# Expert tiles in pairs, biases over 128 rows, and wider operands in attention's matmuls

## The chip, the cores and the metric

The kernel runs on one core of a Trainium2 chip. The metric is the device time of one execution in microseconds (us), lower is better. TensorE (PE, with its weight loads as PEld), VectorE (DVE), ScalarE (ACT), GpSimd (POOL) and SyncE (SP) each work through an instruction stream of their own and meet at semaphores.

## The reference

64 batches of 128 tokens with 256 features pass through gated cross attention and then a top-1 mixture of experts:

```python
x = x + tanh(g_xattn[0]) * attention(layernorm(x), ctx_768)   # 16 heads of 16, 128 keys of 192 features
x = x + tanh(g_ffn[0]) * ffn(layernorm(x))                    # 32 experts, hidden width 64

logits = x_flat @ router_w.T + router_b
routed_idx = argmax(logits)
h = relu(x_flat @ w1[e] + b1[e])
y = relu(h @ w2[e] + b2[e])         # e = routed_idx of the token
```

## The kernel before, in words

Float32 products are made of float16 halves: a value is split into a high part and a remainder ("hi" and "lo"), and a product is three matmuls (`THREE`), the weights scaled by `WS` = 8 so that the remainders stay in range.

**Attention.** The 64 batches go in 16 groups of four. `schedule` is a software pipeline over groups, written out by hand on each engine: while group g is in softmax, later groups are loaded, normed and projected, and earlier ones are normed again and routed. The operands of the scores lie stacked in `qstk` and `kstk`: each half of the 128 partitions holds `STACK` = 48 rows (three splits of 16 head dimensions). The scores for the maximum (L1078) take 48 rows; the transposed scores for the exponential (L1084) take 49, the last row carrying the negated maximum (`ms_row` times `mrow`). The two use different halves of the partitions and are issued in turns. The products with V (L1100) take 18 columns per head (`VW`) and put four heads at 32-partition steps of a bank. A finished group's rows are scattered to expert lists in DRAM by POOL (L569), which keeps rank counts in `run`.

**The start.** ACT scales the weights and takes their high parts, DVE the remainders (L783 to L798). After those stands DVE's layer norm of group 0 (L802), from which everything else in the pipeline follows: POOL's scale, TensorE's transposes, queries.

**Experts.** Up to 96 tiles of 128 tokens (`TILES`), each tile of one expert. Every list is padded to whole tiles: SP writes 128 empty rows behind each of 32 lists (`pad_rows`, L419): 8 before the first tiles, 24 behind the first eight tile loads, and only then goes on with tile 8, since all these DMAs are in SP's one order. A tile passes: load by SP into `gt` (8 buffers), norm on DVE (`normed`, L1002), two transposes (`moved`, L1290), high part on ACT (L744), remainder on DVE (L1008), six matmuls with `w1s` (`hidden`, through the helper at L1177), two ReLUs with bias `b1c` on ACT (L750, L752), remainder on DVE (L1014), one bias matmul over two rows (`ones16` with `b2s`, L1307) and two with `w2s` (L1308, L1309), ReLU on ACT (L759), gate and residual on DVE (`finish`, L1021, with a one-column copy of the row numbers, L1023), scatter to the output by POOL (L590, two for each carry at L463). The expert's number is read from `trow` into a register for four tiles at once (L283) on PE and ACT, and the addresses of the weights are worked out from it in registers. `tiles_schedule` runs the stages skewed by tiles: PE issues `moved(t)`, `hidden(t-1)`, `output(t-3)`.

## Time and profile before

| | us |
|---|---|
| median of 3 runs | 789.5 (787.95 to 791.53) |
| the profiled execution | 786.08 |
| its span, first to last instruction | 784.2 |
| granted TensorE clock, mean over the span | 0.926 of full |

The profile describes one execution. A busy figure is the time an engine spent in instructions; register work, waits and DMA issue are not in it. "Idle before, releaser" says what an engine waited for. A releaser named "issue" is time for which the profile shows no wait.

### The profile page before, as it was taken

The numbers are of one execution on the slowest core, as the hardware profiler recorded it, in microseconds if no ns is written. First come the engines' busy times: TensorE is split into PE (matmuls) and PEld (weight loads), VectorE is DVE, ScalarE is ACT, GpSimd is POOL, SyncE is SP. The second block draws the span as 40 slices with busy tenths as digits, with TensorE's granted clock in tenths as the row PEclk, the third lists the DMA queues.
The fourth block names the chain that finished last, engine by engine and source line by source line (L and its number), as shares of the span: only waits on it lengthen the run. The fifth ranks groups of instructions, "written<-read, shape, count | busy, mean of one in ns | idle before, by whom it ended". The sixth has DMA issues, their size and how long they took to land.

```text
span 784.2 us, 22770 instructions
## 1 busy us (share of the span) xinstructions
PE 618.7 (79%) x7430; PEld 378.2 (48%) x7430; DVE 574.8 (73%) x1575; ACT 468.3 (60%) x996; POOL 460.0 (59%) x690
## 2 busy tenths in 40 slices
PE   1656699999999999999999998788324788888881
PEld 0323354665655655655655655555212444444540
DVE  3324678798898898898898888776542688888882
ACT  4233457667667667666666666446013588878882
POOL 3455536568768768768768764255421366666664
PEclk9967899999999999999999999999655599999996
DMA  4399757657758658658658646101044454444430
GB/s 128 93 190 190 160 166 190 138 162 198 157 170 200 156 170 203 154 172 203 148 174 202 150 124 125 56 30 58 27 136 152 125 144 132 139 140 139 140 97 0
DMA packets 77867, 110.55 MB, mean 141 GB/s; under 512 B 11559, under 2 KB 64444, under 8 KB 74689
## 3 DMA queue, kind: packets, MB, share of 16 engines
q1 hardware_dynamic: 70080, 92.23, 47.0%
q0 software_dynamic: 7680, 16.93, 6.3%
q8 instruction: 64, 1.05, 0.6%
q14 instruction: 43, 0.34, 0.2%
HBM read 70.68 MB, written 42.27 MB: 144 GB/s over the span
## 4 chain that ended last, share of the span: by engine, by line
PE 40%; issue 18%; DVE 18%; POOL 13%; ACT 6%; DMA 2%; POOLq 1%; SPq 1%; ACTq 0%; DVEq 0%
PE M L1177 11%; POOL out L590 8%; PE AV L1100 6%; PE S L1078 6%; DVE mx L815 6%; PE M L1266 6%; DVE xt L844 4%; DVE ot L922 3%; PE ST L1177 2%; POOL carry_p L463 2%; PE S L1205 2%; DMA w2r<-w 2%; DVE st L886 2%; PE S L1249 1%; ACT pt L643 1%
## 5 line engine op out<-in xcount | busy, mean ns | idle before, releaser
L815 DVE TENSOR_REDUCE mx<-S 128x4 f32<-128x512 f32 x256 | 170.3, 683 | 24.8 <-PE S L1078 23.0
L643 ACT ACTIVATE pt<-ST 128x512 f32<-128x512 f32 x256 | 150.3, 603 | 33.5 <-PE ST L1084 32.5
L1078 PE MATMUL S<-kstk,qstk 48*128 48x128 f16 x1024 | 101.3, 221 | 18.8 <-DVE mx L815 15.8
L1100 PE MATMUL AV<-pt,v 128*18 128x128 f32 x2048 | 103.5, 280 | 5.5 <-ACT pt L643 5.5
L1084 PE MATMUL ST<-qstk,kstk 49*128 49x128 f16 x1024 | 101.0, 220 | 0.5 <-ACT pt L643 0.5
L1078 PEld LDWEIGHTS S<-kstk,qstk 48*128 48x128 f16 x1024 | 57.9, 95 | 82.9 <-issue 47.2
L463 POOL TENSOR_TENSOR carry_p<-zero_e 128x1 f32<-128x1 f32 x97 | 22.9, 236 | 111.4 <-DVE posi L837 54.9
L1177 PE MATMUL ST<-qs,w1s 128*128 128x128 f16 x576 | 67.2, 236 | 9.3 <-issue 4.7
L569 POOL DMA_INDIRECT expert_rows<-x,posi x64 | 63.3, 988 | 17.2 <-issue 17.2
L744 ACT CAST qs<-S 128x256 f16<-128x256 f32 x96 | 35.7, 371 | 60.2 <-PE S L1290 58.6
L1290 PE MATMUL S<-ident,yin 128*128 128x128 f32 x192 | 41.5, 302 | 33.5 <-DVE yin L1002 24.6
L1177 PEld LDWEIGHTS ST<-qs,w1s 128*128 x576 | 42.9, 102 | 38.4 <-issue 30.8
L590 POOL DMA_INDIRECT out<-xin,posn x48 | 49.0, 1021 | 18.4 <-issue 18.4
L1177 PE MATMUL M<-xt,wq_s 128*128 128x512 f16 x192 | 54.0, 426 | 7.4 <-DVE xt L844 7.4
L844 DVE TENSOR_TENSOR xt<-M,xt 128x512 f16<-128x512 f32 x64 | 43.3, 678 | 22.4 <-ACT xt L676 17.3
L1002 DVE TENSOR_SCALAR yin<-x 128x256 f32<-128x256 f32 x96 | 40.6, 422 | 25.3 <-DMA x<-expert_rows 25.1
L1084 PEld LDWEIGHTS ST<-qstk,kstk 49*128 49x128 f16 x1024 | 57.2, 94 | 3.4 <-issue 1.7
L590 POOL DMA_INDIRECT out<-xn,posn x48 | 48.4, 1009 | 17.4 <-issue 17.2
L1266 PE MATMUL M<-wo_s,xt 128*128 128x256 f16 x384 | 46.0, 278 | 10.9 <-DVE xt L844 10.9
L1100 PEld LDWEIGHTS AV<-pt,v 128*18 128x18 f32 x2048 | 35.7, 96 | 33.6 <-ACT pt L643 10.0
L681 ACT ACTIVATE qs<-M,bqk 128x512 f16<-128x512 f32 x32 | 22.0, 687 | 46.9 <-PE M L1177 46.9
L721 ACT CAST xt<-S 128x512 f16<-128x512 f32 x32 | 17.2, 589 | 53.9 <-PE S L1249 53.9
(182 smaller groups left out, 1497.9 us busy)
## 6 DMA issues: line engine op xcount, KB each, us to landing
x<-expert_rows SPq DMA_DIRECT2D x96, 130.0 KB, 2.1
xin<-x SPq DMA_DIRECT2D x16, 512.0 KB, 8.0
yin<-ctx_t SPq DMA_DIRECT2D x16, 512.0 KB, 7.9
q_image<-qs SPq DMA_DIRECT2D x64, 128.0 KB
k_image<-ks SPq DMA_DIRECT2D x64, 128.0 KB
qstk<-q_image SPq DMA_DIRECT2D x32, 256.0 KB, 5.3
kstk<-k_image SPq DMA_DIRECT2D x32, 256.0 KB, 7.7
xres<-x SPq DMA_DIRECT2D x16, 512.0 KB, 6.5
```

Source lines behind the costliest of these rows:

```text
L569: g_.indirect_dma_start(out=rows[:, :], out_offset=bass.IndirectOffsetOnAxis(ap=posi[:, b:b + 1], axis=0), in_=x2[:, r.par, b, :], in_offs ...
L590: g_.indirect_dma_start(out=out, out_offset=bass.IndirectOffsetOnAxis(ap=ido[:, m:m + 1], axis=0), in_=yo[m], in_offset=None, bounds_check ...
L643: a_.activation(pt[:, c % NPT, :], ST[c % 2][:], ACT.Exp, scale=0.25 / (WS * WS)).then_inc(s_["exp_done"], 1)
L815: v_.reduce_max(mx[:, b, CH * cc:CH * cc + CH], S[(c + 1) % 2][:].rearrange("p (h t) -> p h t", h=CH), X).then_inc(s_["s_max"], 1)
L844: v_.tensor_tensor(dst, src, hi, ALU.subtract).then_inc(s_[done], 1)
L1002: v_.tensor_scalar(gn[:, n % 2, :], gt[:, n, 0:D], gt[:, n, D:D + 1], gt[:, n, D + 1:D + 2], ALU.mult, ALU.add).then_inc(s_["f_norm"], 1)
L1078: last = t_.matmul(S[(c + 1) % 2][:, cols], qstk[row:row + STACK, n1.tri, hp, tok], kstk[row:row + STACK, n1.tri, hp, tok], start=True, st ...
L1084: last = t_.matmul(ST[c % 2][:, cols], kstk[row:row + STACK + 1, g.tri, hp, tok], qstk[row:row + STACK + 1, g.tri, hp, tok], start=True, s ...
L1100: last = t_.matmul(AV[b % 2][32 * i:32 * i + VW, cc * P:(cc + 1) * P], v[:, g.tri, h:h + VW], pt[:, c % NPT, i * P:(i + 1) * P], start=Tru ...
L1177: last = t_.matmul(bank, w, m, start=(n == 0), stop=(n == len(pairs) - 1))
L1266: last = t_.matmul(M[b // 2][:, (b % 2) * D:(b % 2) * D + D], at[:, i, t, tok], wo_s[:, j, t, :], start=(t == 0 and n == 0 and b % 2 == 0) ...
L1290: last = t_.transpose(S[n % 2][:, k * P:(k + 1) * P], gn[:, n % 2, k * P:(k + 1) * P], ident[:])
```

## The change

Five things. (1) In attention the score matmuls take 63 rows and 64 rows (`TOP` = 63) in place of 48 and 49: the rows between hold zeros, which four memsets of DVE write at the start (two on `kstk` behind the bank memsets, two on `qstk` behind the `wk` remainder; each 32 partitions x 3 x 8 x 512 float16), and the row of the maximum moves from 48 to 63. SP waits for them (`stk_zero`) before its first writes to each stack. (2) The products with V take 32 columns. (3) Both expert biases become matmuls over 128 rows: a table `b2hl` of bias rows, and a column of `pick16` that picks the expert's; `b1c` goes, and with it one of the two ReLUs. Now `hidden` has seven matmuls for each tile. (4) Expert tiles go in pairs: 512-wide instructions for two tiles on ACT and DVE, except for the norm, of which DVE does the even tile and ACT the odd one. (5) 16 tile buffers; all expert loops written out; of the padding writes ACT issues the second and third eight before it begins with tiles, SP the first eight, and the last eight behind its first eight tile loads.

```diff
+TOP = 63
-        b1c = sb("b1c", [P, E])
-        b2hl = sb("b2hl", [E, 2, D], F16)
+        b2hl = sb("b2hl", [P, 2, D], F16)
+        pick16 = sb("pick16", [P, E], F16)
...
 SP
+            sp.wait_ge(s_["stk_zero"], 2)
             for buf in range(3):
                 for t in range(KT):
-                    sp.dma_start(kstk[64 * t + STACK:64 * t + STACK + 1, buf, :, :],
+                    sp.dma_start(kstk[64 * t + TOP:64 * t + TOP + 1, buf, :, :],
...
+                    sp.wait_ge(s_["stk_zero"], 4)
                     wait(sp, q_out, a.count(64, 64))
...
-            for n in range(2):
-                sp.dma_start(b2s[n:n + 1, :], b2hl[:, n, :]).then_inc(s_["b2_rows"], 16)
...
+            def tiles_of(k):
+                for m in range(k * NG, k * NG + NG, NG // 2):
+                    first = load_row(sp, 1, m, NG // 2, PADS)
+                    for t in range(m, m + NG // 2):
+                        wait(sp, s_["f_out"], t // 2 + 1 - NT // 2)
+                        sp.dma_start(gt[t % NT // NG][:, t % NG, :], rows[bass.ds(first[t - m], P), :]
+                                     ).then_inc(t_in[t % NT], 16)
             tiles_of(0)
-            for k in range(1, E // PADS_AT):
-                pad_rows(k)
+            pad_rows(sp, 3)
...
 ACT
+            act.wait_ge(s_["p_rows"], 1)
+            act.wait_ge(pad_out, 16)
+            pad_rows(act, 1)
+            pad_rows(act, 2)
...
-                a_.activation(hs[:, n % 2, :], ST[n % 2][:, 0:P], ACT.Relu, bias=b1c[:, bass.ds(e, 1)],
-                              scale=1.0 / WS).then_inc(s_["f_hs"], 1)
-                a_.activation(hr[H:P, n % 2, :], ST[n % 2][H:P, 0:P], ACT.Relu, bias=b1c[H:P, bass.ds(e, 1)],
-                              scale=1.0 / WS).then_inc(s_["f_hr"], 1)
+                a_.activation(hs[:, i, :, :], ST[i][:, 0:2 * P].rearrange("p (u t) -> p u t", u=2), ACT.Relu
+                              ).then_inc(s_["f_hs"], 1)
+                for d, stage in ((1, normed), (0, moved_hi), (-1, hidden_hi), (-2, relu_out)):
...
 DVE
             v_.memset(AV[1][:], 0.0).then_inc(s_["av_set"], 1)
+            for t in range(2):
+                v_.memset(kstk[64 * t + 32:64 * t + 64, :, :, :], 0.0).then_inc(s_["stk_zero"], 1)
             dve.wait_ge(s_["w_hi"], 2)
             v_.tensor_tensor(wq_s[:, 1, :, :], wraw[:, 0:2, :], wq_s[:, 0, :, :], ALU.subtract).then_inc(s_["w_lo"], 1)
             v_.tensor_tensor(wk_s[:, 1, :, :], wraw[:, 2:4, :], wk_s[:, 0, :, :], ALU.subtract).then_inc(s_["w_lo"], 1)
+            for t in range(2):
+                v_.memset(qstk[64 * t + 32:64 * t + 64, :, :, :], 0.0).then_inc(s_["stk_zero"], 1)
             dve.wait_ge(s_["b2_hi"], 2)
-            v_.tensor_tensor(b2hl[:, 1, :], b2raw[:], b2hl[:, 0, :], ALU.subtract).then_inc(s_["b2_lo"], 1)
+            for n in (E, 3 * E):
+                v_.tensor_tensor(b2hl[n:n + E, :, :], b2raw[n:n + E, :, :], b2hl[n:n + E, :, :], ALU.subtract).then_inc(s_["b2_lo"], 1)
...
+                for d, stage in ((1, normed), (0, moved_lo), (-1, hidden_lo), (-2, finish)):
...
 PE
-                        last = t_.matmul(S[(c + 1) % 2][:, cols], qstk[row:row + STACK, n1.tri, hp, tok],
-                                         kstk[row:row + STACK, n1.tri, hp, tok], start=True, stop=True)
+                        last = t_.matmul(S[(c + 1) % 2][:, cols], qstk[row:row + TOP, n1.tri, hp, tok],
+                                         kstk[row:row + TOP, n1.tri, hp, tok], start=True, stop=True)
...
-                    last = t_.matmul(AV[b % 2][32 * i:32 * i + VW, cc * P:(cc + 1) * P], v[:, g.tri, h:h + VW],
+                    last = t_.matmul(AV[b % 2][32 * i:32 * i + 32, cc * P:(cc + 1) * P], v_all[:, h:h + 32],
...
+            def experts(j):
+                for u in range(2):
+                    t = 2 * j + u
+                    one[t] = pe.snap((words[t // PACK] >> (5 * (t % PACK))) & (E - 1))
+                    held[t] = pe.snap(one[t] * D)
...
+                for u in range(2):
+                    e = held[2 * j + u]
+                    bank = ST[i][:, u * P:(u + 1) * P]
+                    t_.matmul(bank, b2hl[:, 1, 0:P], pick16[:, bass.ds(one[2 * j + u], 1)].to_broadcast([P, P]), start=True, stop=False)
+                    for n in range(KT * 3):
+                        k, (w, x_) = n // 3, THREE[n % 3]
+                        last = t_.matmul(bank, w1s[:, w, bass.ds(e + k * P, P)], gx[:, i, x_, u, k, :],
+                                         start=False, stop=(n == KT * 3 - 1))
...
-                t_.matmul(bank, ones16[:], b2s[:, cols], start=True, stop=False)
+                    t_.matmul(bank, pick16[:, bass.ds(one[2 * j + u], 1)].to_broadcast([P, P]), b2hl[:, 0, :], start=True, stop=False)
...
+                if p0 is not None:
+                    if p0[0] % 4 == 0:
+                        for n, word in enumerate(load_row(pe, 0, p0[0] // 2, 2, E ** PACK - 1)):
+                            words[p0[0] // 2 + n] = word
+                    moved(p0)
+                    experts(p0[0])
+                if p1 is not None:
+                    hidden(p1)
+                if p2 is not None:
+                    output(p2)
```

## Rows read from the trace of the kernel before

**Rows 1.** Busy time and clock by stage: attention, then four stretches of the experts.
```profile
core 0: us, PE busy (x) PEld busy (x) DVE busy (x) ACT busy (x) POOL busy (x), PEclk, DMA share, GB/s
100.00:530.00 430.00, 392.91 (x5730) 248.58 (x5728) 360.58 (x909) 278.95 (x521) 278.99 (x416) 1.00 0.61 156
...
582.56:597.00 14.44, 12.84 (x73) 8.32 (x73) 8.63 (x26) 8.44 (x24) 2.08 (x3) 0.50 0.47 144
597.00:612.70 15.70, 0.25 (x2) 0.00 (x0) 0.17 (x1) 0.35 (x1) 0.21 (x1) 0.50 0.49 161
612.70:624.30 11.60, 11.22 (x63) 7.24 (x63) 9.28 (x32) 7.86 (x22) 6.32 (x9) 0.50 0.38 112
624.30:770.70 146.40, 125.94 (x922) 70.78 (x920) 129.01 (x424) 123.27 (x339) 97.98 (x128) 1.00 0.44 127
```

**Rows 2.** Waits, 582 to 625: us in total, times, longest.
```profile
DVE yin L1002 <- DMA x<-expert_rows: 23.0, 3, 16.5
```

**Rows 3.** Timeline of SP's DMA issues, 568 to 625: start, duration, line.
```profile
580.45 5.36 SPq L436 DMA_DIRECT2D x<-expert_rows  x8
587.37 21.38 SPq L419 DMA_DIRECT2D expert_rows<-pad  x24
```

**Rows 4.** Timeline of DVE, 0 to 19.
```profile
1.50 0.48 DVE L781 MEMSET AV<- 128x512 f32 x1
11.84 0.69 DVE L783 TENSOR_TENSOR wq_s<-xn,wq_s 128x512 f16<-128x512 f32 x1 [9.85 <-ACT wk_s L617]
...
17.51 0.69 DVE L798 TENSOR_TENSOR wo_s<-xres,wo_s 128x512 f16<-128x512 f32 x1 [1.25 <-ACT wo_s L637]
18.12 1.07 DVE L802 BATCH_NORM_STATS2 st<-xin 128x6 f32<-128x256 f32 x3
```

**Rows 5.** Timeline of POOL, 0 to 19: two memsets of 128 elements.
```profile
0.78 0.20 POOL L466 MEMSET ident<- 128x128 f32 x1 [0.29 <-POOLq L1362]
...
1.56 0.19 POOL L476 MEMSET hots<- 128x128 bf16 x1
```

**Rows 6.** Groups by form, 641 to 755: busy us, mean ns, idle before.
```profile
L1002 DVE TENSOR_SCALAR yin<-x 128x256 f32<-128x256 f32 x66 | 28.1, 426 | 1.7 <-DMA x<-expert_rows 1.6
L1008 DVE TENSOR_TENSOR qs<-S,qs 128x256 f16<-128x256 f32 x66 | 27.4, 415 | 0.2
...
L1021 DVE SCALAR_TENSOR_TENSOR xin<-xn,tg,x 128x256 f32<-128x256 f32 x34 | 16.5, 484 | 1.9
```

**Rows 7.** The costliest groups, whole span: the 512-wide remainder.
```profile
L844 DVE TENSOR_TENSOR xt<-M,xt 128x512 f16<-128x512 f32 x64 | 43.3, 678 | 22.4 <-ACT xt L676 17.3
```

**Rows 8.** Timeline of PE, 649 to 652.2: a tile at its own pace.
```profile
649.58 0.66 PE L1177 MATMUL ST<-qs,w1s 128*128 128x128 f16 x6
...
651.09 0.68 PE L1177 MATMUL ST<-qs,w1s 128*128 128x128 f16 x6
651.71 0.27 PE L1307 MATMUL AV<-qstk,ones 2*128 x1
651.91 0.28 PE L1308 MATMUL AV<-w2s,ks 128*128 x1
652.03 0.27 PE L1309 MATMUL AV<-w2s,ks 128*128 x1
```

**Rows 9.** Register instructions at L1177 on PE's queue, 641 to 755: ns.
```profile
L1177 PEldq FUSED_REGOPS  x265: 46/46/46, 641.0 to 754.9; - x133
L1177 PEldq ALU_OP  x115: 36/36/36, 642.4 to 754.5; - x115
```

**Rows 10.** Timeline, 540 to 625: 24 matmuls' weight loads at fixed addresses.
```profile
544.53 0.76 PEld L1177 LDWEIGHTS M<-rw_s,xt 128*128 128x128 f16 x24
```

**Rows 11.** Timeline of POOL, 719 to 785: its last pair of scatters.
```profile
773.09 0.21 POOL L463 TENSOR_TENSOR carry_p<-zero_e 128x1 f32<-128x1 f32 x1
...
774.77 0.97 POOL L590 DMA_INDIRECT out<-xn,posn  x1 [0.30 <-issue]
```

More of the change, by code:

```diff
@@ L59 @@
 NG = 8
-BODY = 24
+NT = 16
+PAIRS = TILES // 2
 NOBODY = 1 << 20
@@ L262, in build @@
         pads_done = [sem(f"pads_done{n}") for n in range(E // PADS_AT)]
-        t_in = [sem(f"t_in{n}") for n in range(NG)]
+        t_in = [sem(f"t_in{n}") for n in range(NT)]
         t_out = [sem(f"t_out{n}") for n in range(NG)]
@@ L279, in schedule, with pad_rows @@
                 step(Group(n))
+        def pad_rows(eng, k):
+            for e in range(PADS_AT * k, PADS_AT * k + PADS_AT, PADS_AT // 2):
+                ends = nc.values_load_multi_w_load_instructions(prow[0:1, e:e + PADS_AT // 2], engines=[eng.engine],
+                                                                min_val=0, max_val=PADS)[1]
+                for r in ends:
+                    eng.dma_start(rows[bass.ds(r, P), :], pad[:, :]).then_inc(pads_done[k], 16)
         def load_row(eng, row, first, n, top):
@@ L284, in load_row, with tiles_schedule, pairs @@
                                                             min_val=0, max_val=top)[1]
-        def tiles_schedule(eng, fstep, lead, experts=(), scale=1):
-            words, held = {}, {}
-            def tiles(t):
+        def tiles_schedule(fstep, lead):
+            def pairs(p):
                 def get(d):
-                    j = t + d
-                    if not 0 <= j < TILES:
-                        return None
-                    if d in experts and j not in held:
-                        held[j] = eng.snap(((words[j // PACK] >> (5 * (j % PACK))) & (E - 1)) * scale)
-                    return (j, j % NG, j // NG, held.get(j))
-                return get
-            for t in range(-lead, TILES + 4):
-                if experts and 0 <= t < TILES and t % PACK == 0:
-                    words[t // PACK] = load_row(eng, 0, t // PACK, 1, E ** PACK - 1)[0]
-                fstep(tiles(t))
+                    j = p + d
+                    return (j, j % 2, j % (NG // 2), j // (NG // 2)) if 0 <= j < PAIRS else None
+                return get
+            for p in range(-lead, PAIRS + 3):
+                fstep(pairs(p))
         @block.sync
@@ L757, in relu_out @@
+            def relu_out(p):
+                j, i, m, lap = p
                 act.wait_ge(s_["f_y"], j + 1)
                 wait(act, s_["f_out"], j + (-1))
-                a_.activation(yr[:, n % 2, :], AV[n % 2][:, 0:D], ACT.Relu, scale=1.0 / WS).then_inc(s_["f_yr"], 1)
+                a_.activation(yr[:, i, :, :], AV[i][:].rearrange("p (u n) -> p u n", u=2), ACT.Relu,
+                              scale=1.0 / (WS * WS)).then_inc(s_["f_yr"], 1)
             def fstep(at_):
-                for d, stage in ((0, moved_hi), (-2, hidden), (-4, relu_out)):
-                    t = at_(d)
-                    if t is not None:
-                        stage(t)
@@ L768, in _ @@
-            tiles_schedule(act, fstep, lead=0, experts=(-2,))
+                for d, stage in ((1, normed), (0, moved_hi), (-1, hidden_hi), (-2, relu_out)):
+                    p = at_(d)
+                    if p is not None:
+                        stage(p)
+            tiles_schedule(fstep, lead=1)
         @block.vector
@@ L1025, in fstep @@
             def fstep(at_):
-                for d, stage in ((1, normed), (0, moved_lo), (-2, hidden_lo), (-4, finish)):
-                    t = at_(d)
-                    if t is not None:
-                        stage(t)
-            tiles_schedule(dve, fstep, lead=1)
+                for d, stage in ((1, normed), (0, moved_lo), (-1, hidden_lo), (-2, finish)):
+                    p = at_(d)
+                    if p is not None:
+                        stage(p)
+            tiles_schedule(fstep, lead=1)
@@ L1311, in fstep @@
-            def fstep(at_):
-                t0, t1, t3 = at_(0), at_(-1), at_(-3)
-                if t0 is not None:
-                    moved(t0)
-                if t1 is not None:
-                    hidden(t1)
-                if t3 is not None:
-                    output(t3)
-            tiles_schedule(pe, fstep, lead=0, experts=(-1, -3), scale=D)
+                for u in range(2):
+                    cols = bass.ds(held[2 * j + u], D)
+                    bank = AV[i][:, u * D:(u + 1) * D]
+                    t_.matmul(bank, pick16[:, bass.ds(one[2 * j + u], 1)].to_broadcast([P, P]), b2hl[:, 0, :], start=True, stop=False)
+                    t_.matmul(bank, hs[:, i, u, :], w2s[:, 0, cols], start=False, stop=False)
+                    last = t_.matmul(bank, hs[:, i, u, :], w2s[:, 1, cols], start=False, stop=True)
```

185 lines of the change are left out of this document (91 added, 94 removed).

## The prediction, made before the result was known

> **What bounds the kernel now.** I read the busy time by stage first, then the waits and timelines of the two stages that the change touches most: the first 18 us and the experts.
>
> Attention runs from about 20 to 560 us, at the full clock (1.00, the 2.4 GHz level) from 100 to 530, with PE busy 393 of 430 us and DVE 361 [rows 1]. Both are close to full; neither clock nor a wait leaves much to win there.
>
> The experts take 582.6 to 770.7. The reader is to see four stretches [rows 1]. First eight tiles at half clock (0.50, 1.2 GHz). Then 15.7 us in which every engine is idle: DVE waits for a tile load [rows 2], and SP's timeline says why, 24 padding writes take 21.4 us of its queue ahead of tile 8 [rows 3]. Then 11.6 us more at half clock, and 146.4 us at full clock, where DVE is busy 129.0, PE 125.9, ACT 123.3. In 641 to 755 there are 66 norms in 114 us [rows 6]: 1.73 us for a tile, 3.45 for two.
>
> **The experts' pace, worked out.** DVE falls well off the path. For a pair it does one norm (0.426), one 512-wide remainder (0.678), a 256-wide one for the hidden layer (taken as L1008's 0.415), `finish` at double width (0.484 plus the 0.263 that 256 more elements cost between L1008 and L844) and one small copy: 2.3 to 2.4 us in place of 3.45 [rows 6, 7]. ACT loses a ReLU and gains an odd-tile norm of similar size, and its other instructions double in width for one fixed cost: under 2.4 as well. POOL keeps its two scatters and a carry for each pair; where nothing held it back, carry to end took 775.74 - 773.09 = 2.65 us [rows 11]. None of them is the next bound.
>
> PE is. Left to itself it needs 1.51 us for a tile now (649.58 to 651.09), so 3.0 for two [rows 8]. That is not matmul time. 24 weight loads and matmuls at fixed addresses are issued in 0.76 us, 0.03 each [rows 10], yet six with register addresses take 0.62 (651.09 to 651.71). Between them stand four register instructions (265 fused ones in 66 tiles, 4 a tile, the first ahead of the group, plus one for the next bias matmul), so (0.62 - 6 x 0.03)/4 = 0.11 us each [rows 8, 9], though a row shows only 46 ns of it. The change adds such work: for a pair it computes two further products (`held` apart from `one`) and two addresses into `pick16` for the new bias matmul, +4 x 0.11 = +0.44, and two more matmuls, +2 x 0.03 = +0.06. Waits now stand once for a pair: I count some 2.5 fewer and give each 0.1, -0.25. The pause between the 2-row bias matmul and the next is 0.20 against 0.12 between the two behind it (651.71, 651.91, 652.03) [rows 8]; with 128 rows I expect 0.12, so up to -0.16 a pair, half of it hidden behind register work: -0.08. Register loads of the expert words (two for eight tiles as before) and stray pauses keep what they cost now: between PE's own 3.0 and the real 3.45 lie 0.45, part of them DVE's; I keep 0.3. Sum: 3.0 + 0.44 + 0.06 - 0.25 - 0.08 + 0.3 = 3.47, no better than 3.45. Below, the bound is POOL's and DVE's, 2.8; above, the added 0.5 with none of the savings and all of the 0.45, 3.95, of which I take 3.7 as likely.
>
> The Trainium skill ("TensorEngine Tiling (Array Packing)", "Key Properties") says that a change of tiling mode drains TensorE; by that rule the 0.08 us lost beside the 2-row matmul is such a drain and the change ends it, 96 times. Counted in full that would be -8 us, in place of the -4 above.
>
> **The experts' stall and ends.** ACT is idle when the list ends are known, about 570, and issues 16 pads at about 0.89 us each, 24 in 21.38 [rows 3]: done by about 583, when the first tile has landed. SP's own pads share the DMA engines with them: first tile 1 to 2 us later, +1.5. SP then issues eight tiles (5.4 us), eight pads (7) and goes on with tile 8 at about 595, in time for the consumers, which with 16 buffers never wait for a slot. So the 15.7 us [rows 1] go: -15.7. With no pause in PE's work I take the clock to rise after about three pairs in place of seven pairs' worth of tiles; a tile at half clock takes 2.0 (583 to 597 for about seven), so four pairs x (4.0 - 3.45) = -2. The end: POOL is no longer a pair behind (last `finish` at 770.7, last scatter at 775.7; 2.7 then suffices), -2.3, and the coarser pipeline drains two pair steps in place of four tile steps, +2. Sum of the experts: -15.7 + 1.5 - 2 - 2.3 + 2 = -16.5, say -16, with the pace at +-0. Each 0.1 us in the pace of a pair moves it 4.6 us.
>
> **The start.** Four memsets of 3 x 8 x 512 = 12,288 float16 elements in each of 32 partitions. The trace has no float16 memset on DVE. The nearest row is DVE's float32 one: 0.48 us for 512, and the next began 0.54 after (0.96 to 1.50) [rows 4]: 1.05 ns an element, 13.0 us each. That is the upper end. POOL's 128 elements cost the same 0.2 us in float32 and bfloat16 [rows 5], so the type gave nothing there. Lower ends: two elements a cycle (float16 pairs written as one word), 6.5 us, and four, 3.2. I take 13.0.
>
> The Trainium skill speaks against the change here ("VectorE: DVE Perf Modes", "Zero memsets can be issued as uint32 (trn2)"): a memset takes one cycle per element whatever the dtype, unless a zero one is issued as uint32, which halves the elements. By it the cost is the full rate as written, or the half rate if the build repacks; no row of this trace shows either for DVE.
>
> What waits: DVE is idle from 2.0 to 11.84 [rows 4], so of the first two memsets (2.0 to 28.0) 9.8 us are covered. The `wq` and `wk` remainders follow (1.4), then 26.0 us more, then what stood between 13.1 and 18.12, of which DVE need only do its own 3 us since ACT is long ahead, plus a wider bias remainder and two small adds, +1. So L802 begins at about 59.4 in place of 18.12: +41.3. No work covers it: the norm of group 0 is behind it on DVE, POOL's scale, PE's transposes, all queries and the next loads (SP reloads `xin` when the norm is done) are behind that. SP's six row writes wait for the first two memsets, to 28, before it is needed again. The cost is 4M - 10.7 for a memset of M us above 4.9, and 2M - 0.9 below.
>
> **The rest.** Attention's matmuls issue the same count of instructions with the same 128 columns streamed; rows and stationary columns that were idle now work. Cost 0, bounded at 1% of PE's 393 us there [rows 1], 4 us either way: weight loads of 32 columns in place of 18 one way, some clock early in the pipeline the other. The two `b2s` row writes on SP disappear behind attention: 0.
>
> **Sum.** +41.3 - 16 = +25.3 on the profiled 786.1, 811.4. The profiled execution stood 3.4 below the median of the runs, so 814.8 there: 815.
>
> **The rivals.** (a) Half-rate memsets: for it, that zero pairs fit in a word; against it, POOL's bfloat16 row of full count [rows 5]. M = 6.5: +15.3 - 16 = -0.7, about 789. (b) The other side, faster: memsets at four a cycle, M = 3.2. Then they fit into DVE's idle 9.8 us almost (2M = 6.5) and the second two cost 6.5: +5.6 - 16 = -10.4, 779 to 780. The point from which the start no longer eats the experts' gain is 4M - 10.7 = 16, M = 6.7 us, 0.54 ns an element. (c) Full-rate memsets, but PE's register work overlaps better than I think, so POOL sets the pace at 2.8: 46 x 0.65 = 30 less, 785. For it, PE's rows show 46 ns where I charge 110; against it, the spacing in [rows 8]. (d) The padding does not leave the path, because ACT starts tiles late or the DMA engines are full: the 15.7 come back, 830. Against it, DMA is at 0.49 during the stall [rows 1]. It is inside the tail of the first case.
>
> **Chances.** My forecast 0.50, its own range 800 to 826 from a pace of 3.15 to 3.7; (a) 0.25, 778 to 802 (faster 0.08, same 0.08, slower 0.09); (b) 0.17 (faster 0.15, same 0.02); (c) 0.06 (0.04, 0.01, 0.01); (d) 0.02. Faster by over 0.5% 0.27, within 0.5% 0.11, slower 0.62; 0.5%, 4 us, is about what this kernel's runs can tell from no change. The range reaches down to the middle of (b), 779, and up to 825.
>
> **What would show it.** Four MEMSET rows of DVE on the stacks: 13 us each, or 6.5, or 3.2, and L802's start at 59, 33 or 24. In the experts: no idle stretch after tile 8 and no DVE wait for a load above 2 us; norms of pairs every 3.4 to 3.5 us with DVE near 70% busy and PE's wait "issue"; the carry of POOL waiting for DVE, not the reverse. Memsets under 6.7 us, or a pair pace under 3.1, would make the prediction wrong.

## The result, and the profile after

The changed kernel takes 764.9 us in the median of 10 runs (763.6 to 767.4), the kernel before 788.2 (785.1 to 791.8): a ratio of 0.971, 95% interval 0.969 to 0.973. I had predicted 815, in a range from 779 to 825. It is faster, where I gave slower the larger chance, and it lies below the range.

The profiled executions have spans of 784.2 and 760.4 us, 23.8 apart. Five moments that both traces show divide the difference. The first two are layer norm's first statistics (L802 before, L809 after) and the list of each expert's end (`prow`, L965 and L972). The others are the first norm of a tile in the experts, GpSimd's carry ahead of the fourth pair of scatters, and its 48th and last. The first two columns are the length of each part.

| part | before | after | difference | predicted |
|---|---|---|---|---|
| to layer norm's first statistics | 18.1 | 33.4 | +15.3 | +41.3 |
| attention, to the list of ends | 550.9 | 548.6 | -2.3 | 0 |
| to the experts' first norm | 13.6 | 17.6 | +4.0 | +1.5 |
| to the carry of the fourth pair | 39.3 | 24.1 | -15.2 | -17.7 |
| to the carry of the last pair | 151.2 | 125.6 | -25.6 | -0.3 with the drain and the last scatter |

The last scatter ends 2.65 us behind the last carry in both. So two parts are far off: the start by 26 us and the pace of the pairs by 25.

**The start.** VectorE's timeline of the kernel after, from 0 (start us, duration, engine, line, operation; idle time before it in brackets), where [rows 4] stood before:

```profile
3.35 5.18 DVE L781 MEMSET kstk<- 32x6144 uint32 x1 [1.33 <-issue]
9.86 5.18 DVE L781 MEMSET kstk<- 32x6144 uint32 x1 [1.34 <-issue]
15.07 0.69 DVE L783 TENSOR_TENSOR wq_s<-xn,wq_s 128x512 f16<-128x512 f32 x1
...
17.70 5.18 DVE L786 MEMSET qstk<- 32x6144 uint32 x1 [1.33 <-issue]
24.21 5.18 DVE L786 MEMSET qstk<- 32x6144 uint32 x1 [1.33 <-issue]
...
33.40 0.74 DVE L809 BATCH_NORM_STATS2 st<-xin 128x6 f32<-128x256 f32 x2
```

The reader is to see the type and the size: 6,144 elements of uint32, where the source writes 12,288 of float16. One occupies VectorE for 6.51 us (9.86 - 3.35, or 24.21 - 17.70). The row has 5.18 of that and calls the other 1.33 "issue", so only the spacing shows the cost. That is 1.06 ns a word, my rate of 1.05 for a float32 [rows 4], on half the elements.

**The experts.** The stages of the kernel after (us, busy times of PE, PEld, DVE, ACT, POOL, granted clock, DMA share, GB/s):

```profile
599.57:609.00 9.43, 8.04 (x62) 6.05 (x62) 5.08 (x10) 5.16 (x10) 0.00 (x0) 0.64 0.57 171
609.00:617.00 8.00, 3.51 (x25) 2.11 (x23) 2.73 (x8) 2.91 (x6) 2.20 (x3) 0.76 0.64 177
617.00:623.70 6.70, 6.60 (x59) 5.45 (x57) 5.14 (x12) 4.03 (x9) 4.42 (x6) 0.77 0.63 182
623.70:745.00 121.30, 109.17 (x1015) 82.70 (x1012) 94.94 (x210) 82.03 (x167) 95.26 (x128) 1.00 0.50 149
```

Against [rows 1] the idle stretch of 15.7 us is gone, but a thin one is left (609 to 617). In the last row PE is busy 90% of the time, where it was 86%, and VectorE 78% in place of 88%. The issues of padding writes and tile loads, from the whole timeline of 580 to 632, with [rows 3] before:

```profile
583.80 13.60 ACTq L290 DMA_DIRECT2D expert_rows<-pad  x16
583.97 6.81 SPq L290 DMA_DIRECT2D expert_rows<-pad  x8
596.66 5.37 SPq L430 DMA_DIRECT2D x<-expert_rows  x8
599.57 0.41 DVE L1009 TENSOR_SCALAR yin<-x 128x256 f32<-128x256 f32 x1 [10.28 <-DMA x<-expert_rows]
...
603.58 5.44 SPq L290 DMA_DIRECT2D expert_rows<-pad  x8
...
610.64 5.75 SPq L430 DMA_DIRECT2D v<-expert_rows  x8
```

SyncE issues tile 8 at 610.64, 14.0 us behind its first load; I had 14.5 (580.5 to about 595). But the engines use up the first eight tiles in less: VectorE has nothing left at 609. So a wait of 3.8 us for tile 8 remains of the stall (waits, 583 to 625; us in total, times, longest; before in [rows 2]):

```profile
DVE yin L1009 <- DMA v<-expert_rows: 3.8, 1, 3.8
```

**The pace.** TensorE's timeline of the kernel before once more, with the rows between the two hidden groups of [rows 8] (649.58 and 651.09), and then the kernel after:

```profile
650.22 0.26 PE L1307 MATMUL AV<-qstk,ones 2*128 x1
...
650.64 0.38 PE L1290 MATMUL S<-ident,yin 128*128 128x128 f32 x2
```

```profile
692.70 0.60 PE L1312 MATMUL S<-ident,yin 128*128 128x128 f32 x4
693.14 0.22 PE L1322 MATMUL ST<-pick,b2hl 128*128 x1
...
693.91 0.23 PE L1322 MATMUL ST<-pick,b2hl 128*128 x1
...
694.60 0.27 PE L1336 MATMUL AV<-b2hl,pick 128*128 128x256 f16 x1
...
694.94 0.27 PE L1336 MATMUL AV<-b2hl,pick 128*128 128x256 f16 x1
...
695.15 0.27 PE L1338 MATMUL AV<-w2s,ks 128*128 x1
696.35 0.30 PE L1312 MATMUL S<-ident,yin 128*128 128x128 f32 x1 [0.92 <-DVE qs L1015]
```

Read from start to start, a pair needed 2 x (0.45 transposes + 0.63 hidden + 0.42 output) = 3.0 before. It needs 0.44 + 1.46 + 0.66 = 2.56 after: from the start of four transposes to the next group is no longer than it was from the start of two, the hidden groups take 0.20 more than before, the output groups 0.18 less. The 0.92 in the last row comes at every fourth pair, where TensorE loads the next two words of expert numbers (the row names VectorE, whose work had long ended): 0.23 a pair. By GpSimd's carries the last 30 pairs take (749.30 - 663.61)/30 = 2.86 us each, and 3.43 in the kernel before; below, "pace" is this figure for each kernel.

Two pairs are a small sample. The means of all whole groups from 640 to 740, from the start of a group to the start of the next, give for a pair:

| us for a pair | before | after |
|---|---|---|
| transposes, to the hidden group | 0.97 | 0.48 |
| hidden groups, with the bias | 1.27 | 1.43 |
| output groups, with the bias, the waits and the loads of words behind them | 1.23 | 0.94 |
| sum | 3.47 | 2.85 |

The transposes themselves are not faster. Two of them are followed after 0.22 where nothing else stands between (run 15 below), 0.11 each, and so are the four here. Before, another 0.23 or more stood between two transposes and the hidden group, once a tile. TensorE's queue first waits there, for VectorE's remainder and for ScalarE's second ReLU of the tile before, and then runs register instructions that work out the weights' addresses. These are that ReLU and the first register instructions of the hidden group at 651.09, then those of the kernel after for the one at 693.14 (duration in ns; first and last start in us):

```profile
650.39 0.36 ACT L752 ACTIVATE yin<-ST,b1c 64x128 f32<-64x128 f32 x1
```

```profile
L1177 PEldq ALU_OP  x1: 36/36/36, 650.9 to 650.9; - x1
L1177 PEldq FUSED_REGOPS  x1: 46/46/46, 651.0 to 651.0; - x1
```

```profile
L1322 PEldq ALU_OP  x1: 36/36/36, 692.7 to 692.7; - x1
L1322 PEldq FUSED_REGOPS  x1: 42/42/42, 692.8 to 692.8; - x1
L1325 PEldq FUSED_REGOPS  x2: 46/46/46, 693.0 to 693.1; - x2
```

Before, the ReLU ends at 650.75, two register instructions follow, and only then the hidden group starts; it is like this, the wait over within 0.05 us of the end of that ReLU, in 40 of 58 tiles from 640 to 740, and in none of 35 pairs after. After, the queue is past its waits at 692.7, as the first transpose starts, four such instructions run while the four transposes do, and the bias matmul follows the last transpose at once. So a wait went, and with it register work came under cover. The two can't be told apart here, and no run isolates them.

All register instructions of the four lines that have them, 640 to 740 (duration in ns: least, median, most), for 70 tiles:

```profile
L1322 PEldq ALU_OP  x124: 36/36/36, 640.0 to 739.8; - x124
L1322 PEldq FUSED_REGOPS  x71: 42/42/47, 640.2 to 739.9; - x71
L1325 PEldq FUSED_REGOPS  x280: 46/46/51, 640.3 to 739.6; - x140
L1337 PEldq ALU_OP  x70: 32/34/36, 641.0 to 738.5; - x70
L1338 PEldq ALU_OP  x70: 32/32/32, 641.1 to 738.6; - x70
```

That is 615 for 70 tiles, 8.8 a tile. Before, L1177 had 268 and 117 for 67 tiles from 640 to 755 and L1307 to L1309 66 each, 8.7 a tile. I had counted four more for a pair; there are none more, since L1336 has no such row: its address is the one that the hidden layer's bias matmul has used already.

### The profile page after: what moved, and what is told of

It reads as the page before. It is cut to its first block, busy times and chain, and to the rows that moved or that the text cites. A ratio compares the mean times of both kernels' runs of the same rounds, so it can differ in the third digit from the quotient of the medians.

```text
span 760.4 us, 21600 instructions
## 1 busy us (share of the span) xinstructions
PE 596.8 (78%) x7526; PEld 393.8 (52%) x7526; DVE 558.6 (73%) x1342; ACT 423.9 (56%) x805; POOL 456.8 (60%) x690
## 3 DMA queue, kind: packets, MB, share of 16 engines
q8 instruction: 64, 1.05, 0.6%
## 4 chain that ended last, share of the span: by engine, by line
PE 54%; DVE 23%; issue 7%; ACT 6%; DMA 3%; SPq 3%; POOL 2%; POOLq 0%; ACTq 0%; DVEq 0%
PE M L1186 11%; PE AV L1109 7%; PE S L1087 7%; DVE mx L822 6%; PE M L1275 6%; PE ST L1325 6%; DVE xt L851 4%; DVE ot L929 3%; PE S L1312 2%; PE ST L1186 2%; PE S L1214 2%; PE ST L1322 2%; DMA w2r<-w 2%; DVE st L893 2%; PE S L1258 1%
## 5 line engine op out<-in xcount | busy, mean ns | idle before, releaser
L1087 PE MATMUL S<-kstk,qstk 63*128 63x128 f16 x1024 | 101.2, 221 | 17.2 <-DVE mx L822 15.3
L1109 PE MATMUL AV<-pt,v 128*32 128x128 f32 x2048 | 106.0, 285 | 5.1 <-ACT pt L631 4.8
L1093 PE MATMUL ST<-qstk,kstk 64*128 64x128 f16 x1024 | 101.0, 220 | 0.5 <-ACT pt L631 0.5
L1087 PEld LDWEIGHTS S<-kstk,qstk 63*128 63x128 f16 x1024 | 57.8, 95 | 79.5 <-issue 45.2
L1093 PEld LDWEIGHTS ST<-qstk,kstk 64*128 64x128 f16 x1024 | 57.2, 95 | 3.2 <-issue 1.8
L1109 PEld LDWEIGHTS AV<-pt,v 128*32 128x32 f32 x2048 | 41.4, 108 | 32.9 <-ACT pt L631 9.4
L576 POOL DMA_INDIRECT out<-xin,posn x48 | 48.3, 1007 | 12.4 <-issue 10.4
L490 POOL TENSOR_TENSOR ve<-mv,eps_c 128x4 f32<-128x4 f32 x32 | 6.6, 205 | 76.2 <-DVE mv L815 76.0
L1312 PE MATMUL S<-ident,yin 128*128 128x128 f32 x192 | 32.2, 291 | 25.4 <-DVE yin L1009 15.4
L1133 PE MATMUL M<-ident,xn 128*128 128x128 f32 x128 | 23.3, 315 | 34.7 <-POOL xn L564 34.7
L1275 PEld LDWEIGHTS M<-wo_s,xt 128*128 128x128 f16 x384 | 37.2, 99 | 19.6 <-issue 14.8
```

The lines of the kernel that those rows point to most:

```text
L576: g_.indirect_dma_start(out=out, out_offset=bass.IndirectOffsetOnAxis(ap=ido[:, m:m + 1], axis=0), in_=yo[m // 2][:, m % 2, :], in_offset= ...
L1087: last = t_.matmul(S[(c + 1) % 2][:, cols], qstk[row:row + TOP, n1.tri, hp, tok], kstk[row:row + TOP, n1.tri, hp, tok], start=True, stop=True)
L1093: last = t_.matmul(ST[c % 2][:, cols], kstk[row:row + TOP + 1, g.tri, hp, tok], qstk[row:row + TOP + 1, g.tri, hp, tok], start=True, stop= ...
L1109: last = t_.matmul(AV[b % 2][32 * i:32 * i + 32, cc * P:(cc + 1) * P], v_all[:, h:h + 32], pt[:, c % NPT, i * P:(i + 1) * P], start=True, ...
L1275: last = t_.matmul(M[b // 2][:, (b % 2) * D:(b % 2) * D + D], at[:, i, t, tok], wo_s[:, j, t, :], start=(t == 0 and n == 0 and b % 2 == 0) ...
L1312: last = t_.transpose(S[i][:, col:col + P], gn[:, i, u, k * P:(k + 1) * P], ident[:])
```

## The experiments

Each is the changed kernel (764.9 us) with one edit, unless it says otherwise; the kernel before ran beside all of them, with medians from 786.5 to 787.6.

**1 and 2. Where the start's 15 us come from.** The first drops the rows that need the memsets:

```diff
-TOP = 63
+TOP = STACK
-                v_.memset(kstk[64 * t + 32:64 * t + 64, :, :, :], 0.0).then_inc(s_["stk_zero"], 1)
-                v_.memset(qstk[64 * t + 32:64 * t + 64, :, :, :], 0.0).then_inc(s_["stk_zero"], 1)
```

> The changed kernel with scores over 48 and 49 rows again: no stack memsets, no waits for them; V stays at 32 columns. Theory A (the 63 rows do nothing for attention; the memsets are a pure cost at the start): layer norm starts 15.3 us earlier, of which attention had regained 2.3, so about 13 us less than the changed kernel: 752. Theory B (full rows help attention, by the clock or by fewer drains): attention's stretch grows by several us and less than 8 us is left of the gain, 757 or more.

The second changes the value of two memsets:

```diff
-                v_.memset(qstk[64 * t + 32:64 * t + 64, :, :, :], 0.0).then_inc(s_["stk_zero"], 1)
+                v_.memset(qstk[64 * t + 32:64 * t + 64, :, :, :], 1.0).then_inc(s_["stk_zero"], 1)
```

> The changed kernel with the two memsets of qstk writing 1.0 in place of 0.0 (those rows meet zeros in kstk). Theory A (a zero float16 memset is issued as half as many 32-bit words, one word a cycle; a non-zero one is not): these two take 13 us each in place of 6.5, the first layer norm starts 13 us later, 765 + 11 to 13 = 776 to 778. Theory B (any float16 memset runs at two elements a cycle): same rows, same time, 765.

The first took 755.8 us (ratio to before 0.963, 0.958 to 0.968), 9 less than the changed kernel for a start 13.8 earlier (19.6 in place of 33.4): between the two theories, some 5 us short of what the start gives. The second took 776.8 (0.987, 0.983 to 0.990), 12 more, and its rows on VectorE are those that I had predicted for all four:

```profile
18.98 10.30 DVE L786 MEMSET qstk<- 32x12288 f16 x1 [2.61 <-issue]
31.89 10.30 DVE L786 MEMSET qstk<- 32x12288 f16 x1 [2.62 <-issue]
```

31.89 - 18.98 = 12.91 us, against 13.0 predicted. So a float16 memset does run at one element a cycle; only the zero ones are issued as words. The Trainium skill ("VectorE: DVE Perf Modes", "Zero memsets can be issued as uint32 (trn2)") describes this form, and the two rows agree with it.

**3 and 4. Attention's part alone, and the padding alone,** both as edits to the kernel before.

> The kernel before with only the attention part of the change: memsets, 63 and 64 rows, V over 32 columns; experts as before. Theory A (start +15.3, attention regains about 2): 788 + 13 = 801, and the experts' stretch of 193 us unchanged. Theory B (the new rows and columns speed attention up by more, and what looked like regained time is theirs): under 797.

> The kernel before with only the padding writes moved: 8 on SP ahead of the first tiles, 16 on ScalarE, 8 on SP behind the first eight tiles; single tiles, eight slots, otherwise as before. Theory A (the stall of 15.7 us in the experts is SP's 24 padding writes ahead of tile 8): the stall shrinks to a few us, 788 - 12 = 776, down to 774 if the clock rises earlier as well. Theory B (ScalarE is now late with its own tiles, since it issues 16 writes at 0.85 us before its first, 13.6 us): the first tiles start about 3 us later and less than 9 us remains, 779 or more.

The core of the second:

```diff
-            for k in range(1, E // PADS_AT):
-                pad_rows(k)
+            pad_rows(sp, 3)
...
+            act.wait_ge(s_["p_rows"], 1)
+            act.wait_ge(pad_out, 16)
+            pad_rows(act, 1)
+            pad_rows(act, 2)
```

Attention's part alone made the kernel slower, 799.6 (1.015, 1.012 to 1.019), 12.8 more: by itself it doesn't pay for its memsets. The padding alone gave 778.6 (0.989, 0.984 to 0.993), 8 less, nearer to theory B: its first tile came 18.4 us behind the list of ends in place of 13.6, and from there to the last carry the experts took 11.8 less. To the carry of the fourth pair it was 17.0 less; 5.2 went back behind it, where the granted clock was 0.90 (from 640 on) in place of 0.99.

**5. Are full rows worth anything?** Memsets kept, matmuls over 48 and 49 rows.

> The changed kernel with its memsets and their waits, but scores over 48 rows and products over 49 as before. Theory A (the 63 and 64 rows are worth nothing in attention; the 4 us by which the kernel without memsets fell short of its 13.8 us earlier start are attention's own scatter): same as the changed kernel, 765 within 2. Theory B (the full rows are worth about 5 us in attention, through the clock or fewer changes of tile shape): 769 to 771.

771.1 us (0.980, 0.976 to 0.984), 6 more: theory B. Three further pairs of kernels give the same sign. Run 3 hardly does: its start came 13.7 later than in the kernel before and it took 12.8 more, which leaves 1 us for the full rows and V's 32 columns together. Those columns were never tested alone; in the profiles a product with V takes 280 ns in the mean before and 285 after.

**6, 7 and 8. Which engine sets the pace.**

```diff
+                carry(5)
+                carry(4)
                 carry(6).then_inc(s_["f_carry"], 1)
```

> The changed kernel with two more one-column adds on GpSimd ahead of each pair's two scatters (0.2 us each by their rows). Theory C (GpSimd's carry and two scatters set the pace of a pair, 2.85 us): each pair takes 0.3 to 0.4 longer, 46 pairs, 14 to 18 us: about 780. Theory D (TensorE still sets the pace, at 2.85, less than I had counted, and GpSimd is merely close to full): unchanged to +5, 765 to 770.

> The changed kernel with only the even tile of each pair scattered to the output; odd tiles are computed and left out. GpSimd's work per pair falls from 2.7 to 1.6 us. Theory C: the pace falls to TensorE's own, about 2.7 from the spacing of its transposes, 765 - 46 x 0.15 = 758 or less. Theory D: same pace of 2.85, and only the last scatter's 1.3 us go: 763 to 765.

> The changed kernel with TensorE loading four words of expert numbers for eight pairs at once, in place of two for four pairs. Its chain shows a gap of 0.92 to 0.98 us at each such load, every 11.5 us. Theory D (TensorE sets the pace, so its loads are on the path): six of twelve gaps go, 765 - 5 = 760. Theory C (GpSimd sets the pace): no change, 765.

With two more adds on GpSimd 777.8 (0.990, 0.986 to 0.993), pace 3.15. With one scatter in place of two 763.5 (0.970, 0.967 to 0.973), pace 2.84, and GpSimd now waits for VectorE ahead of most carries. With half as many loads of words 762.6 (0.968, 0.966 to 0.971), pace 2.79; one load of four words costs 1.3 to 1.4 where one of two costs 0.92 to 1.08, so a good part of the saving went back. Taking 1.1 us of work for each pair from GpSimd gave next to nothing, so GpSimd alone doesn't set the pace. Run 8's 2.3 us lie between the two theories, but all three kernels with four words (8, 17 and 18) have a pace of 2.76 to 2.79: TensorE's work is on the path, as theory D has it.

GpSimd stands at the same limit, though. In the changed kernel it waits for VectorE only 8 times between 664 and 750, 3.0 us in all, so its own work fills 2.76 of the 2.86. Its carry and two scatters repeat every 2.66 at the least, with the two adds every 2.93; with the adds no carry waits any more, GpSimd takes over, and the time comes near theory C's.

**9. The price of a register instruction.**

```diff
-                    held[t] = pe.snap(one[t] * D)
+                    high = pe.snap(one[t] * (2 * D))
+                    held[t] = pe.snap(((high >> 3) * 4) & (D * (E - 1)))
```

> The changed kernel with two more register instructions on TensorE for each tile (the product with 256 is taken by way of 512, a shift, a factor and a mask, same value): four more for a pair, which is what I had counted for the change. Theory F (my price: each holds TensorE for 0.11 us): a pair takes 0.44 longer, 46 pairs, 20 us: 785. Theory G (the price is what the rows show, 46 ns, or less): +8.5 at most, 765 to 773. Theory H (they run ahead of the matmuls and cost nothing): 765, and then nothing in the count of register instructions explains the pace.

787.4 us (0.998, 0.995 to 1.002), 22 more: theory F. TensorE's rows:

```profile
693.63 0.22 PE L1323 MATMUL ST<-pick,b2hl 128*128 x1
...
694.52 0.23 PE L1323 MATMUL ST<-pick,b2hl 128*128 x1
...
695.48 0.27 PE L1337 MATMUL AV<-b2hl,pick 128*128 128x256 f16 x1
```

The hidden groups take 0.89 and 0.96 in place of 0.77 and 0.69, 0.39 more for four instructions. The pace is 3.38, 0.52 more; the granted clock is 0.90 from 650 to 735, where it was 1.00, and that is likely the rest. So a register instruction that nothing covers costs 0.10 us, close to my 0.11, and the count was wrong. That the price came so near is partly luck. I took 0.03 for a matmul from [rows 10], but those 24 are the router's and stream 32 columns each. The experts' stream 128 and follow one another after 0.055 (in run 13 below, seven in 0.39), and with that the same working gives (0.62 - 0.33)/4 = 0.07.

**10, 13 and 14. Bias matmuls over 2 rows.** All four of a pair, the output's two, and the hidden layer's two; the output's edit:

```diff
-t_.matmul(bank, pick16[:, ...].to_broadcast([P, P]), b2hl[:, 0, :], ...)
+t_.matmul(bank, pick16[0:2, ...].to_broadcast([2, P]), b2hl[0:2, 0, :], ...)
```

> The changed kernel with the four bias matmuls of each pair over 2 rows in place of 128 (it leaves out the biases of nearly all experts). Theory I (each 2-row matmul among 128-row ones delays its successor by the 0.09 us that the rows of before and after show, 0.20 against 0.11, and TensorE sets the pace): 192 x 0.09 = 17, of which half may lie behind register work: 773 to 782. Theory J (the delay is hidden, or TensorE doesn't set the pace): 765 to 768.

> The changed kernel with only its two output-bias matmuls of a pair over 2 rows, as they were before the change (it leaves out the output bias of nearly all experts). Theory I (a 2-row matmul costs TensorE 0.2 us beside its neighbours: 0.54 us from one output group to the next in the kernel with all four biases over 2 rows, 0.33 with 128): a pair takes 0.4 longer, 3.2 in place of 2.85, 765 + 16 to 19 = 781 to 784. Theory J (my 0.08 for a pair, or hidden): 765 to 769.

> The changed kernel with only the two hidden-layer bias matmuls of a pair over 2 rows (it leaves out that bias of nearly all experts). In the kernel with all four over 2 rows the hidden group was not longer but shorter, 0.60 us from bias to bias in place of 0.72. Theory I (each 2-row matmul costs 0.2 us wherever it stands): 3.2 a pair, 781 or more. Theory M (ahead of the hidden group the pause covers the four register instructions behind it, so it costs nothing and gains nothing beyond 0.1 a tile): 2.75 to 2.9 a pair, 760 to 767.

The output's two: 770.7 (0.977, 0.970 to 0.984), pace 2.96. The hidden layer's two: 764.4 (0.971, 0.964 to 0.978), pace 2.86. TensorE's rows with the output's two:

```profile
692.98 0.28 PE L1336 MATMUL AV<-b2hl,pick 2*128 2x256 f16 x1
693.19 0.28 PE L1337 MATMUL AV<-w2s,ks 128*128 x1
693.31 0.27 PE L1338 MATMUL AV<-w2s,ks 128*128 x1
693.52 0.28 PE L1336 MATMUL AV<-b2hl,pick 2*128 2x256 f16 x1
...
693.96 0.60 PE L1312 MATMUL S<-ident,yin 128*128 128x128 f32 x4
694.39 0.22 PE L1322 MATMUL ST<-pick,b2hl 128*128 x1
...
694.78 0.22 PE L1322 MATMUL ST<-pick,b2hl 128*128 x1
```

There are pauses on both sides of a 2-row matmul: it follows its predecessor by 0.21 and is followed after 0.21, in place of 0.11, so a tile's output takes 0.54 in place of 0.34. But the first hidden group behind it takes 0.39 in place of 0.77, since its register instructions run ahead in the pauses. Net it is 0.10 a pair, close to my 0.08 and far from theory I's 0.4; for the hidden layer's theory M holds. The Trainium skill ("TensorEngine Tiling (Array Packing)", "Key Properties") says that a change of tiling mode drains TensorE; the pauses on both sides agree. Counted in full, at 0.20 for each of the 96, they would be 19 us; the run shows 5.8.

With all four over 2 rows the pace was 2.99, as with the output's two. But ten runs lay between 773 and 808 (median 787.8), too far apart to price it, and the profiled one, at 778.5, stayed at half clock until 643. What makes these runs differ is open.

**15. The grouping.** All in pairs, but TensorE goes tile by tile:

```diff
-                    moved(p0)
...
-                    hidden(p1)
...
-                    output(p2)
+                for u in range(2):
+                        moved(p0, (u,))
+                        hidden(p1, (u,))
+                        output(p2, (u,))
```

> The changed kernel with TensorE going through each pair tile by tile (transposes, hidden, output of the even one, then of the odd one), all else in pairs. Theory N (grouping is what pays: before the change two transposes held TensorE 0.45 us, after it four hold it 0.44, so each change from transposes to matmuls costs about 0.23): 0.4 to 0.46 more for a pair, 765 + 18 to 21 = 783 to 786. Theory O (the transposes are simply faster or the trace misplaces them; what paid were fewer waits): 765 to 770.

781.5 us (0.992, 0.990 to 0.995), 16.6 more, pace 3.22, +0.36. By the number this is near theory N, but the rows show another cause. TensorE's, then VectorE's, then TensorE's waits from 640 to 740 (us in total, times, longest):

```profile
691.29 0.38 PE L1313 MATMUL S<-ident,yin 128*128 128x128 f32 x2
691.51 0.23 PE L1325 MATMUL ST<-pick,b2hl 128*128 x1
...
692.45 0.38 PE L1313 MATMUL S<-ident,yin 128*128 128x128 f32 x2
693.25 0.23 PE L1325 MATMUL ST<-pick,b2hl 128*128 x1 [0.42 <-DVE qs L1015]
```

```profile
692.33 0.69 DVE L1015 TENSOR_TENSOR qs<-S,qs 128x512 f16<-128x512 f32 x1 [0.73 <-ACT qs L743]
```

```profile
PE ST L1325 <- DVE qs L1015: 9.5, 23, 0.5
```

The odd tile's two transposes (691.29) are followed after 0.22, so going from transposes to matmuls costs nothing there, and theory N's 0.23 for each such change is refuted. The even tile's hidden group (693.25) waits for VectorE's remainder. That is made for both tiles at once, so it can't begin before the odd tile's transposes are through, and in this order TensorE has too little other work until it ends, at 693.02. These waits add up to 9.5 us in 31 pairs, 0.31 of the 0.36. Theory O has the number wrong, 765 to 770. The run shows that TensorE's order has to fit the pairs of the other engines; what grouping is worth against the kernel before it doesn't show.

**11, 12 and 16. Towards a better kernel.**

> The changed kernel with SyncE issuing tiles 8 to 15 ahead of the last eight padding writes. Theory K (the wait of 3.8 us for tile 8 is the queue of padding writes ahead of it, and the clock's fall at 613 comes from that pause): no wait for tile 8, clock full from about 607 on, 3.8 + 3.4 less: 758. Theory L (the padding writes only move their delay to tile 16, or pads 1 on ScalarE's queue are what tile 8 waits for): 762 to 765.

```diff
             tiles_of(0)
-            pad_rows(sp, 3)
...
                 tiles_of(k)
+                if k == 1:
+                    pad_rows(sp, 3)
```

760.6 us (0.964, 0.959 to 0.970), 4 less. VectorE no longer waits for tile 8 and the clock doesn't fall at 613; of the 7 us that theory K promised 4 came.

> The changed kernel, full rows kept, with its zeroing spread: kstk's first block and a third of its second on VectorE (8.7 us, within its idle time to 12), the rest and qstk on GpSimd, which is idle from 7.5 to 21. Theory A (full rows are worth nothing): layer norm starts at 20 in place of 33.4, the same as the kernel with 48 rows and no memsets, 755.8 within 2. Theory B (full rows are worth 5 to 6 us, as the kernel with memsets and 48 rows says): 750 to 751.

> The changed kernel with its zeroing spread over VectorE and GpSimd as in the last one, and GpSimd's part written as 32-bit words. In the last one GpSimd took 10.4 us for 12,288 float16 elements (0.84 ns each, no conversion to words as on VectorE), until 35.4, and VectorE's add at 16.7 took 8.35 us in place of 0.35. Theory P (GpSimd's price is for an element of either size): its part ends at about 21.5, layer norm starts at 20 to 21, 765 - 13 + 1 = 752 to 754. Theory Q (its price is for a byte): no gain over the last one, 764.

The first of these two took 763.9 (0.969, 0.963 to 0.974), no gain, and its rows say why, GpSimd's and then VectorE's:

```profile
14.57 20.75 POOL L489 MEMSET qstk<- 32x12288 f16 x2
```

```profile
16.24 0.42 DVE L799 TENSOR_TENSOR gbias<-AV,ot 128x256 f32<-128x256 f32 x1 [0.18 <-PE AV L1054]
16.70 8.35 DVE L802 TENSOR_SCALAR gbias<-gbias,tg 128x256 f32<-128x256 f32 x1
```

On GpSimd zeros are not turned into words: 12,288 elements take 10.4 us, and it isn't free before 35.3. Written as words in the source, the two take 10.48 together; the kernel took 752.6 (0.954, 0.947 to 0.960): theory P. GpSimd's price is for an element of either size, 0.85 ns. (What I call VectorE's add in that expectation is this scaling of the output bias.)

**17 and 18. All together,** with the rows full and with 48 rows.

> Everything that helped together: full rows with the zeroing spread and in 32-bit words (752.6 measured), VectorE's scaling of the output bias moved behind the first layer norm's statistics (it was held for 5 us by GpSimd's zeroing: -3), tiles 8 to 15 ahead of the last padding writes (-4), the first eight padding writes split between SyncE and ScalarE and eight put on GpSimd (first tile 3 us earlier: -3), four words of experts at once (-2). If the parts add up: 741. If they hide one another (the padding writes of three queues slow each other, or GpSimd's are late for tile 16): 745 to 750.

> The same, but scores over 48 and 49 rows, with no zeroing at all and the scaling of the output bias where it was. Layer norm starts at 19.6, about 2 us ahead of what GpSimd's zeroing allows in the other. Theory A (full rows are worth nothing): 2 less than the kernel with full rows, 739. Theory B (full rows are worth 3 to 6 us): 1 to 4 more than it, 742 to 745.

742.9 us (0.942, 0.938 to 0.946) and 747.2 (0.949, 0.945 to 0.952): 22 less than the changed kernel, 5.8% less than before. The parts add up to within 2 us of the sum. And with full rows it is 4.3 us faster for nearly the same start (19.7 and 19.4): theory B.

## Why the prediction was wrong

**The memsets (predicted 13.0 us each, the start +41.3).** The step that failed is the choice of the upper end. The conversion of my 4M - 10.7 held exactly: with M = 6.5 it gives the +15.3 that the trace shows, and rival (a) had it. What misled me was GpSimd's row of a bfloat16 memset, which I took as evidence for VectorE [rows 5]: GpSimd writes zeros element by element (run 12), VectorE only other values (run 2). This is 26 us of the 50.

**The pace of a pair (predicted 3.47, measured 2.86).** TensorE is on the path, as I said, with GpSimd at the same limit. The step that failed is the +0.44 for added register work: the count of register instructions didn't change, so the term is 0, though such an instruction does cost 0.10 us where nothing covers it (run 9). A second error is that the sum carries the 3.0 us of before over whole. Part of it was the wait for ScalarE's second ReLU and register work behind it, between the transposes and the hidden group. By the means above that stretch gives 0.49 of the gain; what share the wait has in it and what share the cover by four transposes stays open. The other terms are small. Two more matmuls cost 0.055 each and not 0.03. The 2-row pause is worth 0.10 where I had 0.08 (run 13). The output groups with all waits gave 0.29, that pause included, where I had 0.25 for the waits and 0.08 for it. Together 3.47 - 0.49 + 0.16 - 0.29 = 2.85. Rival (c), 785 us at a pace of 2.8, had the time of a pair, and a part of its mechanism: after the change register work does overlap, though it cost its price before. That GpSimd alone then sets the pace is refuted by run 7. Over the 44 pairs between the fourth and the last carry my error of 0.61 is 27 us, and the table shows 25.

**The end (predicted -2.3 and +2).** The last scatter ends 5.3 us behind VectorE's last `finish`, where I had 2.7 and the kernel before had 5.1. GpSimd, near its own limit, is still behind at the end, so the -2.3 didn't come.

**The experts' stall (predicted -16.2 with the later first tile and the clock, measured +4.0 - 15.2 = -11.2).** The direction was right and the size 5 us short. The first tile came 4.0 later, not 1.5, and of the wait for tile 8, which I had put at nothing, 3.8 us were left. Against that the clock probably gave more than my 2: it was granted 0.64 to 0.77 in the 24 us from the first norm on, where the kernel before had 0.50 for 41.7 [rows 1]. Rival (d) is refuted by runs 4 and 11.

**Attention (predicted 0 within 4, measured -2.3 in the profile).** The -2.3 itself says little: in ten profiles with the same attention and the same start this stretch takes 547.6 to 553.6 us. I called the full rows worth nothing, and they are worth 4 to 6 us in four comparisons: run 5, run 1 (a start 13.8 earlier gave 9), run 16 against run 1 (a start 3 us later, yet 3 us faster), run 18 against 17. Run 3, with 1 us, is the one that doesn't fit, and it stays open. The matmuls are no faster, 221 ns over 63 rows and 221 over 48 in run 5. In three of the five profiles with 48 rows the clock fell for 10 to 14 us late in attention, and in none of the 15 with full rows, though shorter falls of some 3 us stand in most of both; from 480 to 504 in run 18 and run 17:

```profile
480.00:504.00 24.00, 21.52 (x308) 13.46 (x304) 16.62 (x46) 12.65 (x23) 11.31 (x18) 0.72 0.25 61
```

```profile
480.00:504.00 24.00, 18.37 (x337) 12.04 (x336) 20.75 (x51) 13.97 (x25) 13.18 (x19) 1.00 0.32 73
```

At 0.72 TensorE is busier (21.52 of 24) with less done (308 matmuls in place of 337). But run 5 and the kernel before had no such fall there, so that the clock is the cause is argued and not shown.

**The balance.** The change is a gain of 37 us in the experts and attention's few, paid for with 15 us at the start, of which a better place for the zeroing gives back 12 (run 16). My sum added the full price of the start to a pace without gain.

## What to carry to other kernels

Count instructions in a way that sees what is reused, and check the count of the kernel before by the same method: the price that I had worked out from spacings came near the measured one, and the wrong count next to it cost 20 us. On an engine bound by short instructions look at what the queue waits for ahead of its register work and what runs beside it: in the changed kernel the waits end sooner and four transposes in a row cover the work, and from the transposes to the hidden groups a pair takes 0.48 us in place of 0.97. When a run's time agrees with a theory, look at its rows too: run 15 had the right time and the wrong cause. And a transfer or a memset that delays the very first step is paid in full, so put it where an engine is idle, in the widest elements, and check that no other engine is held by it.

## What the runs showed that I had not expected

- **VectorE held by GpSimd.** The scaling of `gbias`, 128x256 float32 in SBUF, takes 0.35 us alone and 8.35 in run 12: it starts at 16.70 and ends at 25.05, just when the first of GpSimd's two memsets of `qstk` should (14.57 + 10.4). In run 16 it took 5.36, from 16.42 to 21.78, with GpSimd's zeroing over at 21.63. The TENSOR_TENSOR operations ahead of it (0.42 and 0.69 us) ran beside GpSimd's memset at full speed. The Trainium skill ("SBUF — State Buffer", "SBUF: two separate sides") describes an exclusive lock of a port pair that VectorE and GpSimd share, held for a whole instruction; these rows agree with it.
- **Price by element.** A memset costs 1.05 to 1.06 ns an element on VectorE and 0.85 on GpSimd in 32 partitions, for float16 and 32-bit words alike; the words halve it.
- **A 2-row matmul pauses TensorE on both sides** (0.21 and 0.21 in place of 0.11), and register instructions behind it run ahead in the pause.
